# Attention of group 0 split into seven early positions and one merged position; group 1's value sums moved to TensorE

## What was changed

Group 0 is the first half of the tokens and positions 0 to 3 as queries. Its softmax over the keys 0 to 6, and the value products of these, are made inside the last chain: maximum and difference on VectorE (unit 7), exponentials on ScalarE, four products of seven rows on VectorE (units 9, 12, 14, 14), their sums on TensorE into `acc` by adding products with the identity (in the place of idle filling matmuls), the sum of the weights at unit 17. Once position 7's q/k/v is there, one score per query and head is made, a new maximum, two rescaling factors, and the two parts are multiplied with their shares and added by TensorE as it turns them. GpSimd makes all scores of position 6, and those of position 7 for the second half, from `att`, which is loaded inside the loop instead of behind it; VectorE keeps two jobs of position 7. Of group 1's value products VectorE now makes all four and TensorE adds three of them (before: VectorE two sums, TensorE one, GpSimd one). The third softmax moves ahead of group 0's router; filling matmuls change in number.

```diff
-        EARLY_DVE = {13: [(1, ("q", LAST - 1, LAST))], 15: [(1, ("k", LAST - 1, LAST - 1))]}
-        EARLY_POOL = [(m, j) for m in range(LAST) for j in range(JT)][:-1]
-        POOL_SCORES = [(1, ("k", LAST, LAST)), (1, ("q", LAST, B))]
+        EARLY_POOL = [(m, j) for m in range(LAST - 1) for j in range(JT)]
+        POOL_SCORES = [(0, "k", LAST - 1, 0, GT), (0, "k", LAST - 1, GT, LAST - 1 - GT), (0, "q", LAST - 1, 0, LAST),
+                       (1, "k", LAST - 1, 0, LAST - 1), (1, "q", LAST - 1, 0, LAST),
+                       (1, "k", LAST, 0, LAST), (1, "q", LAST, 0, B)]
+        SCORES_FOR = [1, 3, len(POOL_SCORES), len(POOL_SCORES)]
-        POOL_VALUES = [[3], [3], [1, 3], [1, 3]]
-        TURNED_SUMS = [{0: he, 1: zf, 2: hT}, {2: zf}, {}, {}]
+        POOL_VALUES = [[], [], [1, 3], [1, 3]]
+        TURNED_SUMS = [{}, {0: zf[:, :], 1: kq[:, 0:B * P], 2: ring_dve[:, B * P:2 * B * P]}, {}, {}]
...
# GpSimd, behind the loop
+            mask_of(LAST)
+            pool.wait_ge(down_done, B * UNITS)
+            scores()
+            query_states(LAST, last=True)
+            for _ in range(4):
+                scores()
...
+            scores()
+            scores()
...
# VectorE
+            def old_softmax():
...
+                st(vec.tensor_reduce(m_old, by_head, AX.X, ALU.max))
+                st(vec.tensor_tensor(by_head, by_head, m_old.unsqueeze(3).broadcast_to((P, GT, H, LAST)), ALU.subtract))
+            def old_values(t):
...
+                vec.tensor_tensor(EARLY_SLOTS[t][:, 0:LAST * P].rearrange("p (s h d) -> p s h d", h=H, d=DH),
+                                  att3(0)[:, 0:LAST, 2 * P:3 * P].rearrange("p s (h d) -> p s h d", d=DH),
+                                  w.unsqueeze(3).broadcast_to((P, LAST, H, DH)), ALU.mult).then_inc(old_prod, 1)
+            def merge_last():
...
+                st(vec.tensor_tensor(p3, q4, row[:, P:2 * P].unsqueeze(1).broadcast_to((P, GT, P)), ALU.mult))
+                st(vec.tensor_reduce(both[:, NH:2 * NH], kq[:, 0:GC].rearrange("p (a d) -> p a d", d=DH), AX.X, ALU.add))
+                st(vec.tensor_tensor(m_new, both[:, 0:NH], both[:, NH:2 * NH], ALU.max))
+                st(vec.tensor_tensor(both3, both3, m_new.unsqueeze(1).broadcast_to((P, 2, NH)), ALU.subtract))
+                store_qkv(B, LAST, 1, True)
+                dve.wait_ge(merge_exp, 1)
+                dve.wait_ge(old_step, 3)
+                st(vec.tensor_tensor(l_old, l_old, both[:, 0:NH], ALU.mult))
+                st(vec.tensor_tensor(l_old, l_old, both[:, NH:2 * NH], ALU.add))
+                st(vec.reciprocal(m_new, l_old))
+                for own, to in ((both[:, 0:NH], both[:, 0:NH]), (both[:, NH:2 * NH], share)):
+                    vec.tensor_tensor(to, own, m_new, ALU.mult).then_inc(share_done, 1)
...
+                vec.tensor_tensor(part[0], acc[:, :].rearrange("p (t h d) -> p t h d", h=H, d=DH), by_dim[0],
+                                  ALU.mult).then_inc(turned_prod, 1)
...
+                vec.tensor_tensor(part[1], own.unsqueeze(1).broadcast_to((P, GT, H, DH)), by_dim[1],
+                                  ALU.mult).then_inc(turned_prod, 1)
...
-            scores(0, ("k", LAST, LAST))
-            store_qkv(B, LAST, 1, True)
-            s0 = softmax(0)
-            softmax_norm(0, *s0)
-            values(0)
-            scores(0, ("q", LAST, B))
+            merge_last()
+            scores((0, "k", LAST, GT, LAST - GT))
+            scores((0, "q", LAST, 0, B))
             attention_out(0)
             s1 = softmax(1)
             s2 = softmax(2)
+            s3 = softmax(3)
             h_low_part(0)
             route(0)
...
# TensorE
+            def old_sums(t, a, z):
...
+                for k in range(a, z):
+                    last = mmul(acc[:, t * P:(t + 1) * P], ident[:, :], EARLY_SLOTS[t][:, k * P:(k + 1) * P],
+                                start=(t == 0 and k == 0), stop=(t == GT - 1 and k == LAST - 1))
...
+            def turn_merged():
+                for k in range(2):
+                    pe.wait_ge(turned_prod, k + 1)
+                    for i in range(GT):
+                        last = mmul(pg[0][:, i * P:(i + 1) * P], kq[:, (k + 1) * GC + i * P:(k + 1) * GC + (i + 1) * P],
+                                    ident[:, :], start=(k == 0 and i == 0), stop=(k == 1 and i == GT - 1))
+                last.then_inc(atT_ready, 1)
...
-            keep_busy(34)
-            turn_values(0)
+            keep_busy(11)
+            turn_merged()
             keep_busy(2)
             project_out(0)
-            keep_busy(20)
+            keep_busy(22)
             turn_h(0)
-            keep_busy(2)
+            keep_busy(5)
             router(0)
...
```

More of the change, by code:

```diff
@@ L193, in build @@
         hn = sb("hn", GROUPS * GC)
+        merge = sb("merge", 4 * GT * H)
         assert place["at"] <= weights_end, (place["at"], weights_end)
@@ L315, in slot_of @@
             return ring[:, (k % 2) * B * P:(k % 2 + 1) * B * P]
-        EARLY_DVE = {13: [(1, ("q", LAST - 1, LAST))], 15: [(1, ("k", LAST - 1, LAST - 1))]}
-        EARLY_POOL = [(m, j) for m in range(LAST) for j in range(JT)][:-1]
-        POOL_SCORES = [(1, ("k", LAST, LAST)), (1, ("q", LAST, B))]
[L325 to L329, removed]
-        POOL_VALUES = [[3], [3], [1, 3], [1, 3]]
-        TURNED_SUMS = [{0: he, 1: zf, 2: hT}, {2: zf}, {}, {}]
+        EARLY_POOL = [(m, j) for m in range(LAST - 1) for j in range(JT)]
[5 more added lines that the diff above has]
+        TURNED_SUMS = [{}, {0: zf[:, :], 1: kq[:, 0:B * P], 2: ring_dve[:, B * P:2 * B * P]}, {}, {}]
+        TURNED_BEFORE = 2
+        EARLY_SLOTS = [he[:, :], zf[:, :], ring_dve[:, 0:B * P], ring_dve[:, B * P:2 * B * P]]
+        NH = GT * H
+        both, m_new, l_old = merge[:, 0:2 * NH], merge[:, 2 * NH:3 * NH], merge[:, 3 * NH:4 * NH]
+        share = pu[0][:, 0:NH]
         NORMAL_ACT = [GT // 2, GT, GT, GT // 2]
         sums_until = {}
-        BETWEEN = {(0, 2): [("turn_values", 1)], (0, 3): [("project", 1)], (0, 6): [("turn_h", 1)],
-                   (0, 7): [("router", 1), ("turn_values", 2), ("exp", 3), ("expert", 1), ("project", 2), ("turn_onehot", 1)],
+        BETWEEN = {(0, 0): [("turn_value", 0)], (0, 1): [("turn_value", 1), ("turn_value", 2), ("turn_values", 1)],
+                   (0, 6): [("turn_h", 1)],
+                   (0, 7): [("router", 1), ("turn_values", 2), ("expert", 1), ("project", 2), ("turn_onehot", 1)],
                    (1, 3): [("turn_h", 2)], (1, 4): [("router", 2)], (1, 6): [("expert", 2)],
@@ L345, in build, with score_products, scores_at, wait_for_qk @@
                    (2, 7): [("turn_onehot", 3)]}
+        PROJECT_INSIDE = {(0, 2): 1}
         NORMAL_Z = {(3, 1): 0, (3, 4): 1, (3, 7): 2}
         HIGH_DVE = (13, 14)
-        def score_products(eng, slot, j, job, done):
-            side, b, n = job
+        def score_products(eng, slot, job, done):
+            j, side, b, a, n = job
             own, other = (0, P) if side == "q" else (P, 0)
             out3 = slot[:, 0:n * P].rearrange("p (s c) -> p s c", c=P)
-            in0, in1 = att3(j)[:, 0:n, other:other + P], att3(j)[:, b, own:own + P]
+            in0, in1 = att3(j)[:, a:a + n, other:other + P], att3(j)[:, b, own:own + P]
             eng.tensor_tensor(out3, in0, in1.unsqueeze(1).broadcast_to((P, n, P)), ALU.mult).then_inc(done, 1)
[L359 to L367, removed]
+        def scores_at(job):
+            j, side, b, a, n = job
+            return sc4(j)[:, b, a:a + n, :] if side == "q" else sc4(j)[:, a:a + n, b, :]
+        def wait_for_qk(eng, job):
+            if job[2] == LAST:
+                eng.wait_ge(qkv_done, JT * LAST + job[0] + 1)
+            eng.wait_ge(ld_att[job[0]], 32)
         def x2_part(g):
@@ L372, in x2_part, with shares_of @@
             return x2_all[:, :].rearrange("p (b j c) -> p b j c", b=B, c=P)[:, b0:b0 + GT, g // 2, :]
+        def shares_of(g, i):
+            if g == 1:
+                return r0[:, i * H * B:(i + 1) * H * B].rearrange("p (h s) -> p s h", s=B)
+            return sc4(g // 2)[:, GT * (g % 2) + i]
         def value_products(eng, slot, g, i, done):
-            j, t = g // 2, GT * (g % 2) + i
             eng.tensor_tensor(slot.rearrange("p (s h d) -> p s h d", h=H, d=DH),
-                              att3(j)[:, :, 2 * P:3 * P].rearrange("p s (h d) -> p s h d", d=DH),
-                              sc4(j)[:, t].unsqueeze(3).broadcast_to((P, B, H, DH)), ALU.mult).then_inc(done, 1)
+                              att3(g // 2)[:, :, 2 * P:3 * P].rearrange("p s (h d) -> p s h d", d=DH),
+                              shares_of(g, i).unsqueeze(3).broadcast_to((P, B, H, DH)), ALU.mult).then_inc(done, 1)
         @block.sync
@@ L432, in load_scores, with load_rows @@
                              qkvp_dram[:, 0:m + 1, j, 0:2 * P]).then_inc(ld_kq, 16)
+            def load_rows(j, a, z):
+                sp.dma_start(att[j][:, a * W:z * W].rearrange("p (b c) -> p b c", c=W),
```

(183 more changed lines are left out.)

27 lines of the change are left out of this document (9 added, 18 removed).

## The computation

```python
def _L0_ffn_ref(x, in_proj_w, ...):            # T = 8 positions, B = 256 tokens, C = 128
    qkv = x @ in_proj_w.T + in_proj_b
    q, k, v = ...                               # (8, 256, 16, 8)
    scores = jnp.einsum('tbhd,sbhd->bhts', q, k) * scale
    attn = jax.nn.softmax(scores, axis=-1)      # over the 8 positions s
    ctx = jnp.einsum('bhts,sbhd->tbhd', attn, v).reshape(T, B, C)
    attn_out = ctx @ out_w.T + out_b
    h = _layernorm(x + attn_out, ln1_g, ln1_b)
    probs = softmax(flat @ router_w.T + router_b);  assign = max index of the top two
    out = expert[assign](flat)                  # 8 experts: gelu MLP 128 -> 128 -> 128
    return _layernorm(h + out, ln2_g, ln2_b)
```

## The kernel as it stood

| | before |
|---|---|
| time, median of 3 runs | 601.81 us (601.12 to 602.71) |
| the profiled execution | 601.0 us, span 599.2 us |
| busy, share of the span | PE 93%, VectorE 80%, ScalarE 47%, GpSimd 44% |
| chain that ended last | PE 61%, VectorE 21%, issue 10%, GpSimd 4% |

### One profiled run, no edit

One profiled execution on the slowest core, in us unless ns is written; L12 is line 12 of the kernel. 1 busy time (PEld: TensorE's weight loads), 2 busy tenths in 40 slices (PEclk: granted clock), 3 DMA queues, 4 the chain that ended last, 5 costly groups with the idle time before them and its releaser, 6 DMA issues.

```text
span 599.2 us, 11081 instructions
## 1 busy us (share of the span) xinstructions
PE 559.3 (93%) x3878; PEld 497.3 (83%) x3878; DVE 477.2 (80%) x897; ACT 282.9 (47%) x528; POOL 262.8 (44%) x228
## 2 busy tenths in 40 slices
PE   9999999999999999999999999999987889999994
PEld 8889899989989998999889888988854766766763
DVE  3797888888797888879887888888767989857575
ACT  6675455636535554644555354536312032554441
POOL 2755304133132616243462528172736658748123
PEclk9999999999999999999999999999997987989988
DMA  8910000000100010120012010102380000000001
GB/s 302 351 55 1 1 19 30 16 1 26 53 0 9 26 61 0 44 70 0 0 53 79 0 53 35 53 0 61 125 350 1 0 2 0 1 2 0 1 20 53
DMA packets 17449, 29.22 MB, mean 49 GB/s; under 512 B 1410, under 2 KB 11914, under 8 KB 17426
## 3 DMA queue, kind: packets, MB, share of 16 engines
q1 hardware_dynamic: 17426, 28.94, 13.8%
HBM read 23.30 MB, written 5.64 MB: 48 GB/s over the span
## 4 chain that ended last, share of the span: by engine, by line
PE 61%; DVE 21%; issue 10%; POOL 4%; ACT 2%; DVEq 1%; DMA 1%; SPq 0%; POOLq 0%; ACTq 0%
PE pu L303 5%; PE pu L305 5%; PE pu L304 5%; PE pg L303 4%; PE acc L303 4%; DVE state L1011 4%; POOL state L504 4%; PE pg L305 4%; PE pg L304 4%; PE acc L304 4%; PE acc L305 4%; DVE h_lo L966 3%; PE r L1750 3%; PE acc L1750 2%; PE r L1530 2%
## 5 line engine op out<-in xcount | busy, mean ns | idle before, releaser
L981 DVE SCALAR_TENSOR_TENSOR hidden<-hidden,coef,pu 128x512 f32<-128x512 f32 x144 | 106.1, 740 | 60.2 <-PE pu L305 34.5
L783 ACT ACTIVATE hidden<-pg 128x512 f32<-128x512 f32 x144 | 85.3, 598 | 118.1 <-PE pg L305 109.7
L966 DVE TENSOR_TENSOR h_lo<-hidden,h_hi 128x512 fp32r<-128x512 f32 x134 | 124.6, 931 | 0.9
L504 POOL TENSOR_TENSOR state<-state,qT 128x512 f32<-128x512 f32 x31 | 42.4, 1367 | 134.5 <-DVE state L1011 134.5
L707 ACT ACTIVATE h_hi<-hidden 128x512 fp32r<-128x512 f32 x120 | 75.2, 627 | 41.9 <-DVE hidden L981 41.9
L303 PE MATMUL pg<-x_hi,w_hi 128*128 (+1 forms) x270 | 81.2, 301 | 0.0
L303 PE MATMUL acc<-h_hi,w_hi 128*128 128x256 f32 x268 | 78.9, 294 | 1.4 <-DVE h_lo L966 1.4
L303 PE MATMUL pu<-x_hi,w_hi 128*128 (+1 forms) x270 | 77.9, 288 | 0.5 <-DVE hidden L981 0.5
L304 PE MATMUL pu<-x_lo,w_hi 128*128 (+1 forms) x270 | 76.4, 283 | 0.0
L305 PE MATMUL pu<-x_hi,w_lo 128*128 (+1 forms) x270 | 76.3, 283 | 0.0
L305 PE MATMUL pg<-x_hi,w_lo 128*128 (+1 forms) x270 | 76.3, 282 | 0.0
(11 more groups left out here) (265 smaller groups left out, 1279.1 us busy)
## 6 DMA issues: line engine op xcount, KB each, us to landing
qkvp_scratch<-stage SPq DMA_DIRECT2D x7, 512.0 KB, 2.6
att<-qkvp_scratch SPq DMA_DIRECT2D x2, 1792.0 KB, 12.1
w_raw_third<-experts SPq DMA_DIRECT2D x2, 768.0 KB, 5.7
w_raw_fourth<-experts SPq DMA_DIRECT2D x2, 768.0 KB, 6.2
w_raw<-experts SPq DMA_DIRECT2D x2, 768.0 KB, 6.3
kq<-qkvp_scratch SPq DMA_DIRECT2D x2, 768.0 KB, 5.0
kq<-qkvp_scratch SPq DMA_DIRECT2D x2, 640.0 KB, 4.2
x_sb<-xT SPq DMA_DIRECT2D x9, 128.0 KB, 2.6
```

Of the source, the lines that this page charges most:

```text
L504: nc.gpsimd.tensor_tensor(s, s, qT[:, :].unsqueeze(1).broadcast_to((P, 2, T)), ALU.mult).then_inc(qs_done, 1)
L783: nc.scalar.activation(hidden[:, s:s + 2 * T], pg[n % 2][:, :], ACT.Silu).then_inc(silu_done, 1)
L966: vec.tensor_tensor(h_lo[:, s:s + 2 * T], hidden[:, s:s + 2 * T], h_hi[:, s:s + 2 * T].bitcast(F32), ALU.subtract).then_inc(lo_done, 1)
L981: vec.scalar_tensor_tensor(out=hidden[:, s:s + 2 * T], in0=hidden[:, s:s + 2 * T], scalar=coef[:, bass.ds(b * NE + n // 2, 1)], in1=pu[n % ...
```

## Forecast, written ahead of the run

VectorE was taken to set the pace from the last chain's end to group 1's experts, PE behind. With 8 us off group 0's attention and 0.5 lost in the chain, these experts start 8 to 9 us earlier: 593.5 us, range 588 to 599.5.

## On the chip

New time over old: 0.9895, so faster.

The changed kernel takes 595.96 us (median of four runs, 595.5 to 597.1) against 602.05 for the kernel before (four runs, 601.12 to 602.71): a ratio of 0.9895, 95% interval 0.9876 to 0.9915, 6.1 us faster. The profiled execution took 595.5 us, span 593.7.

What follows compares the result with a forecast made beforehand.

Steps and rivals of the forecast that it cites:

- Group 0's attention: From the eviction to hn: 18.6 us, nearly all VectorE, shrink so that hn starts 8 us sooner after the eviction.
- about 10.5 us after the eviction: Start of hn: 6.5 us of VectorE merge operations plus about 4 us for the two remaining score jobs, instead of 18.6.
- The last chain: Chain of the last sequence position: two score jobs go, four seven-row products come; end 1 earlier to 2 later, likeliest 0.5 later.
- up to 2.5 us each: In the last chain: cost of each of four seven-row VectorE products, with GpSimd busy on five score jobs.
- Up to group 1's experts: Stretch up to the start of group 1's experts, which was to come 8 to 9 us before 525.53.
- less contention gives perhaps 2 us, partly taken by 16 more TensorE products: From 490 to 525 us: group 1 loses one of two VectorE value sums and GpSimd's share; PE busy at clock 0.79.
- The third softmax ahead of the router: Third softmax moved ahead of group 0's router: up to 1.4 us later there, the same earlier behind.
- Behind group 1's start: After group 1's experts start: what follows is bound by PE and keeps its length.
- The way to the other side: GpSimd's score jobs and added products stretch the last chain 5 us, lower TensorE clock delays group 1: about 604 us; slower 0.10.

## Looking back

### Why the time fell by 6.1 us, and what the prediction had right and wrong

**The main cause.** The first half of the change, group 0's attention in two parts, takes the work of seven of eight positions off the serial stretch behind the last chain: from the eviction (the copy of the last q/k/v out of PSUM) to the start of hn (group 0's hidden rows behind the output projection) 14.16 us are left of 18.59, and the chain itself ends 3.25 us sooner, together 7.7 us. With group 1's value sums put back as they were, and the rest of the change left in, the kernel took 590.6 us, 1.8% (10.9 us) less than before the change. The second half, those sums on TensorE, gives back about 4.6 of these 10.9 us, 3.35 of them in the one stretch that the sums stand in. What is left is the measured gain, 6.1 us by the medians. The 10.9 us are not the split's alone: the filling matmuls and the place of the third softmax stay changed, and in the stretch beside group 0's experts the same 120 matmuls took 19.39 us at clock 1.00 instead of 22.36 at 0.84.

The prediction named 593.5 us: 8 us from group 0's attention, half a us lost in the chain, and up to 1 us more on the way to group 1's experts. Measured were 595.96: the total was near, and its terms were off in both directions.

- **Group 0's attention, 8 us expected, 4.4 measured.** The step that failed is the sum of the merge (the joining of the part of seven positions with that of position 7), "about 10.5 us after the eviction": it counted each operation of the merge and the two score jobs at its own length, although it used GpSimd's interference elsewhere. Measured were 14.16 us. A 64-column multiply took 2.09 us instead of 0.22 and a three-row product 2.50 instead of 0.55, because GpSimd had just begun products of 2.10 and 2.36 us, and VectorE's operations ended only just behind these. With GpSimd's two jobs left out the stretch took 9.53 us and the kernel 2.9 us less. So the sum was about right for a VectorE left alone. The Trainium skill has the rule that was left out of it, on its page "SBUF — State Buffer", section "Who interferes with whom": a VectorE instruction with two SBUF inputs contends with a GpSimd instruction that reads SBUF, their shared pair of ports is an exclusive lock, and who blocks is decided by the order of issue and not by the shape of the operation. The trace agrees with it, in the 2.09 and 0.22 us. TensorE turned the merged parts at the lower clock (3.78 us instead of 2.05), but that added nothing: in the kernel with the sums put back it turned them in 2.05 us, and the stretch took 14.17.
- **The last chain, 0.5 us later expected, 3.25 earlier measured.** The failed step is the price of "up to 2.5 us each" for the four seven-row products. They took 1.04 to 1.09 us each. Of the 3.25 us, 1.26 lie between the masking and the copy of the weights, where VectorE now has two products of 2.07 us together in place of a score job of 2.35 and its sum of 0.95. The other 1.91 lie between that copy and the eviction, on TensorE: in the kernel before the clock had fallen to 0.50, the 1.2 GHz level, behind a wait of 2.85 us, and a wait of 1.63 followed; the value sums stand in these waits now, and it stays at 1.00. The prediction had no term for that. The kernel before, with nothing but 14 more filling matmuls in these waits, ended its chain 1.7 us sooner and took 1.4 us less.
- **Up to group 1's experts, 0 to 1 us more expected, 2.6 lost.** The failed step is "less contention gives perhaps 2 us, partly taken by 16 more TensorE products". It priced by VectorE a stretch that TensorE bounds, and it had no term for the filling matmuls ahead of group 0's experts. First, from the mask product of group 0's first expert to TensorE's turning of group 1's hn TensorE was busy 22.30 of 22.30 us already before the change; less contention on VectorE cannot shorten that, and two more sums of 1.79 us each lengthen it. With these undone the stretch took 19.39 us instead of 22.74, although VectorE's products waited for GpSimd again. The clock hid the loss: in the kernel before it was 0.84 in that stretch, in the changed one 1.00, and what this gave back the sums used up (22.36 and 22.74 us). Second, the ten filling matmuls (five before the change) ahead of the turning of the one-hot, the router's choice of experts, took 4.47 us at the lower clock and held it up by about 2.3 us. They do pay: without them the experts ran at 0.50 up to 498 us and the kernel took 2.4 us more. So group 1's experts started 5.0 us earlier (520.51 instead of 525.53) and not 8 to 9.
- **The third softmax ahead of the router, up to 1.4 us expected there.** Right in direction: from hn to the one-hot 13.38 us instead of 12.44, less than the 1.7 us that VectorE spends on the softmax there; the scaling of hn, 0.60 us instead of 1.60, made up for part. What it gave back further on was not measured by itself.
- **Behind group 1's start, no change expected.** Right: 73.19 us against 73.67.
- **The way to the other side** (the last chain stretched by 5 us, and a longer lower clock) did not come: the chain became shorter, and beside group 0's experts the clock rose from 0.84 to 1.00.

That the total came near is luck, and owed to the chain: 3.25 us earlier, where 0.5 later was expected, made up for the 3.6 us that the merge fell short of. The 2.5 us by which the time missed the forecast are about what was lost on the way to group 1's experts.

### What to carry to other kernels

When work is moved between engines, ask of each stretch which engine is without a pause there: TensorE at 22.30 of 22.30 us had no room for two more sums, however much they relieved VectorE. When work is cut into many small VectorE operations, look at what GpSimd starts in the same microseconds, since any of them can wait out a whole GpSimd instruction. And useful TensorE work put into the waits of a serial chain can count twice, once for itself and once for the clock of what follows.

### What the runs showed of the hardware that was not expected

A VectorE operation on two columns can take 2.10 us: the copy of the counts in the last chain of the changed kernel started at 450.66 and ended at 452.76, when a GpSimd product that ran from 450.65 for 2.09 us was over. In the kernel before, the same copy started 0.64 us ahead of the end of a GpSimd operation and took 0.66. So the chain up to its masking won nothing, though VectorE had been free there for 0.97 us. The two rows, of VectorE and of GpSimd:

```profile
450.66 2.10 DVE L1143 TENSOR_SCALAR cnt_now<-cnt 128x2 f32<-128x2 f32 x1 [0.97 <-PE r L1700]
```

```profile
450.65 2.09 POOL L364 TENSOR_TENSOR ring_pool<-att 128x896 f32<-128x896 f32 x1
```

And ten matmuls that compute nothing, 4.47 us long, were worth 2.4 us net in front of a dense stretch, by TensorE's granted clock behind them (0.89 and 1.00 instead of 0.50).
